# Output products of two attentions between their pairs of turned products, and moved steps around a mixture of eight

## The diff under test

It does three things in one kernel.

A. In both attentions, `through_o(b-4)`, `turn_back(b-3)` and `turn_o(b-2)` stand between pair 0 and pair 1 of the turned products instead of behind both. For b below 4, two idle products (one at b=3) are added behind `turn_tops(b+1)`, ahead of `scores(b+2)`.

B. Around the mixture of eight: two of the keys' products stand behind the first shared products; `k_rows_split(1, 3)` moves from DVE, where it stood ahead of `pick`, to POOL, where it stands ahead of the four `expert_rest`. At the mixture's end POOL's last sum is left to DVE (`add_product(12)`), `add_experts(0)` is done one step earlier, and the last `late` product of PE goes to bank 4 and no longer waits for the one before it to be read.

C. In instance 1 the quads of the queries are produced and split in the order 1, 2, 0, 3.

```diff
@@ turned_scores(b), PE
                     for pair in range(2):
+                        if pair == 1:
+                            if b >= 4:
+                                through_o(b - 4)
+                            if b >= 3:
+                                turn_back(b - 3)
+                            if b >= 2:
+                                turn_o(b - 2)
                         if pair == 0:
                             pe.wait_ge(a_taken, tb + b + 1)
@@ loop over b, PE
-                    if b >= 4:
-                        through_o(b - 4)
-                    if b >= 3:
-                        turn_back(b - 3)
-                    if b >= 2:
-                        turn_o(b - 2)
                     if b == 2 or b < 2 and inst == 1:
                         keep_warm((2, 2, 1)[b], bank[6])
                     if b + 1 < B:
                         turn_tops(b + 1)
+                    if b < 4:
+                        keep_warm((2, 2, 2, 1)[b], bank[score_bank(b + 2, 0)])
                     if b + 2 < B:
                         scores(b + 2)
@@ POOL, ahead of the mixture of eight
+            pool.wait_ge(a_k_raw, 12)
+            nc.gpsimd.tensor_scalar(far_round[:, 1, :].bitcast(f32r), k_raw(1, 3), rest_cols[:, K_REST - 1:K_REST],
+                                    None, ALU.mult).then_inc(a_k_round, 1)
+            pool.wait_ge(a_k_round, 5)
+            nc.gpsimd.tensor_tensor(k_rows[:, 3, 0:HALF], k_raw(1, 3), far_round[:, 1, :], ALU.subtract)\
+                .then_inc(a_k_rows, 1)
             for e in range(4):
                 expert_rest(e)
@@ POOL, steps of the mixture
-                    if k >= 3:
+                    if 3 <= k < 13:
                         pool.wait_ge(e_y, k // 2)
-                    if k < 15:
+                    if k < 13:
                         nc.gpsimd.tensor_tensor(cen[:, 0, :], cen[:, 0, :], wc[:, 0, :], ALU.add).then_inc(e_y, 1)
@@ PE, mixture
-            for n in range(4, 8):
-                k1_rows(n)
+            k1_rows(4)
+            k1_rows(5)
...
+                    if k == 1:
+                        k1_rows(6)
+                        k1_rows(7)
...
-                if (e, c) != (0, 0):
+                if (e, c) == (7, 1):
+                    pe.wait_ge(e_xs, 16)
+                elif (e, c) != (0, 0):
                     pe.wait_ge(e_v, 2 * e + c)
...
             norm_stats(i6, 0)
+            pe.wait_ge(e_v, 16)
             attn_v(1, 0, bank[4])
@@ DVE, mixture
-            k_rows_split(1, 3)
             pick()
...
-                if k == 14:
-                    dve.wait_ge(e_y, 7)
+                if k == 13:
+                    dve.wait_ge(e_y, 6)
                     add_experts(0)
+                    add_product(12)
@@ PE, ACT and DVE of instance 1
+        Q_ORDER = ((0, 1, 2, 3), (1, 2, 0, 3))
-            for n in range(4):
+            for n in Q_ORDER[1]:
                 q_rows_split(1, n)
```

## What the kernel has to compute

```python
x = x + tanh(g_xattn[0]) * L0_xattn(layernorm(x), ctx, mask)     # 16 heads of 8, keys padded
x = x + tanh(g_ffn[0])   * L0_moe(layernorm(x))                  # 16 experts
x = x + tanh(g_xattn[1]) * L1_xattn(...)
x = x + tanh(g_ffn[1])   * L1_ffn(...)
x = x + tanh(g_xattn[2]) * L2_xattn(...)
x = x + tanh(g_ffn[2])   * L2_ffn(layernorm(x))                  # 8 experts, the best 2 of each token
x = x + tanh(g_xattn[3]) * L3_xattn(layernorm(x), ctx, ctx)      # 16 heads of 8
x = x + tanh(g_ffn[3])   * L3_moe(layernorm(x))                  # 64 experts

def L3_xattn(q, k, v):                       # L0_xattn in the same form
    qp, kp, vp = q @ w_q.T + b_q, k @ w_k.T + b_k, v @ w_v.T + b_v
    a = softmax(heads(qp) @ heads(kp).T / sqrt(8))
    return (a @ heads(vp)) @ out_w.T + out_b

def L2_ffn(x):
    scores = softmax(x @ gate_w.T); top_vals, idx = top_k(scores, 2)
    for e in range(8):
        xs = x * weight of e
        h = silu(xs @ w1[e].T + b1[e])
        y += (h @ w2[e].T + b2[e]) * (xs @ w3[e].T + b3[e]) * (e is picked)
    return y + silu(x @ sw1.T) * (x @ sw2.T) @ sw3.T
```

## The kernel as it stood

| | us |
|---|---|
| median of 3 runs (553.42 to 555.39) | 554.67 |
| the profiled execution | 552.33 |
| its span | 550.5 |
| PE busy | 523.2 (95%) |
| DVE busy | 367.8 (67%) |
| ACT busy | 352.9 (64%) |
| POOL busy | 269.1 (49%) |

### Profiler output for the unedited kernel

One profiled execution on the slowest core, in us unless ns is written; L12 is line 12 of the kernel. 1 busy time (PEld: TensorE's weight loads), 2 busy tenths in 40 slices (PEclk: granted clock), 3 DMA queues, 4 the chain that ended last, 5 costly groups with the idle time before them and its releaser, 6 DMA issues.

```text
span 550.5 us, 10063 instructions
## 1 busy us (share of the span) xinstructions
PE 523.2 (95%) x3533; PEld 384.6 (70%) x3533; DVE 367.8 (67%) x700; ACT 352.9 (64%) x695; POOL 269.1 (49%) x251
## 2 busy tenths in 40 slices
PE   8998999999999989998889998999999999999997
PEld 5467767875647877776635555578787888888885
DVE  4899467567626467787675676797286666666665
ACT  3686767565664468888655755667666666666663
POOL 7299674860051000111025888200245888888884
PEclk9999999999999999999999999999999999999999
DMA  8400001710000000000000102000103656666641
GB/s 241 186 3 3 1 35 24 178 45 14 1 0 2 0 1 2 1 2 2 1 0 15 30 15 73 0 2 3 36 15 100 178 167 193 173 174 184 169 129 39
DMA packets 14849, 33.53 MB, mean 61 GB/s; under 512 B 2912, under 2 KB 8432, under 8 KB 14672
## 3 DMA queue, kind: packets, MB, share of 16 engines
q1 hardware_dynamic: 14800, 32.89, 20.9%
HBM read 32.03 MB, written 0.85 MB: 60 GB/s over the span
## 4 chain that ended last, share of the span: by engine, by line
PE 72%; DVE 12%; issue 7%; ACT 6%; POOL 2%; DMA 1%; SPq 0%; ACTq 0%; DVEq 0%; POOLq 0%
PE bank L997 9%; PE bank L998 9%; PE bank L999 9%; PE bank L855 3%; PE bank L701 3%; ACT wa L1603 3%; PE bank L707 3%; PE bank L1393 2%; PE bank L744 2%; PE bank L1267 2%; PE bank L1281 2%; PE bank L1256 2%; PE bank L1224 2%; DVE top_wide L1955 1%; PE bank L835 1%
## 5 line engine op out<-in xcount | busy, mean ns | idle before, releaser
L547 POOL TENSOR_TENSOR h_lo<-wc,h_hi 128x512 fp32r<-128x512 f32 x54 | 70.2, 1303 | 13.8 <-ACT h_hi L1663 13.5
L2193 DVE TENSOR_TENSOR wb<-arena,bank 128x512 f32<-128x512 f32 x64 | 44.0, 688 | 34.3 <-PE bank L999 34.2
L997 PE MATMUL bank<-xn_hi,w_hi 128*128 128x512 f32 x168 | 66.0, 393 | 0.9 <-DVE xn_lo L2204 0.5
L999 PE MATMUL bank<-xn_hi,w_lo 128*128 128x512 f32 x168 | 65.6, 390 | 0.0
L998 PE MATMUL bank<-xn_lo,w_hi 128*128 128x512 f32 x168 | 65.5, 390 | 0.0
L1663 ACT ACTIVATE h_hi<-wc 128x512 fp32r<-128x512 f32 x54 | 34.0, 632 | 37.9 <-DVE wc L2201 28.2
L539 POOL TENSOR_TENSOR w_lo<-ring,w_hi 128x384 fp32r<-128x384 f32 x42 | 42.6, 1016 | 7.4 <-ACT w_hi L1509 7.4
L547 POOL TENSOR_TENSOR h_lo<-arena,h_hi 128x512 fp32r<-128x512 f32 x26 | 33.7, 1296 | 21.2 <-ACT h_hi L1663 21.2
L645 POOL TENSOR_TENSOR x<-x,upd 128x128 f32 x7 | 5.6, 794 | 78.7 <-ACT upd L1519 78.7
L1955 DVE TENSOR_REDUCE top_wide<-bank 128x8 f32<-128x1024 f32 x32 | 37.6, 1217 | 1.3 <-PE bank L803 1.3
L1656 ACT ACTIVATE bank<-bank 128x512 f32<-128x512 f32 x64 | 37.2, 581 | 1.6 <-PE bank L999 1.6
(11 more groups left out here) (375 smaller groups left out, 1374.3 us busy)
## 6 DMA issues: line engine op xcount, KB each, us to landing
arena<-comb_rows SPq DMA_DIRECT2D x64, 256.0 KB, 4.1
ring<-in_experts SPq DMA_DIRECT2D x42, 192.0 KB, 2.4
ring<-in_experts SPq DMA_DIRECT2D x8, 256.0 KB, 3.2
mats<-in_mats SPq DMA_DIRECT2D x1, 1472.0 KB, 10.5
mats<-in_mats SPq DMA_DIRECT2D x1, 832.0 KB, 6.7
mats<-in_mats SPq DMA_DIRECT2D x2, 320.0 KB, 8.3
x<-in_x_t SPq DMA_DIRECT2D x1, 512.0 KB, 4.5
context<-in_ctx_t SPq DMA_DIRECT2D x1, 512.0 KB, 4.9
```

Source lines behind the costliest of these rows:

```text
L547: nc.gpsimd.tensor_tensor(h_lo[:, v % 3, :], hidden_of(v), h_hi[:, v % 3, :].bitcast(f32), ALU.subtract).then_inc(m_h_lo, 1)
L997: mm(out, w, x_, start=start, stop=False)
L999: return mm(out, w_rest, x_, start=False, stop=stop)
L2193: v.tensor_tensor(wb[:, c, :], pair_w[:, slot, c * HALF:c * HALF + HALF], bank[up][:, :], ALU.mult)\
```

## On the chip

| | before | after |
|---|---|---|
| median, us (4 runs each) | 555.03 | 559.62 |
| span of the profiled execution | 550.5 | 557.0 |
| PE busy | 523.2 | 532.0 |

What follows compares the result with a forecast made beforehand. It took a ring of waits across engines, 3.82 us per block, to bound the attention; +3.76 (attentions), +0.44 (idle products) and +0.75 (mixture's front) sum to +4.95, on 554.67 giving 559.6 us, range 556.3 to 561.9.

Runs made afterwards that it cites:

- run 11: Kernel before with POOL's four expert rests behind `pick` and two keys' products behind the first shared products, key split still on DVE: ratio 0.9983 (0.9968 to 0.9998).
- run 5: Kernel before with output steps between two halves of the turned products, each half two quads of all four heads: ratio 1.0141 (0.9989 to 1.0293).
- Run 10: Kernel before with only POOL's four expert rests moved behind `pick`, key split still on DVE: stage 73.56 us against 73.95.

## Looking back

### What to carry over

Before splitting a run of 32-row products on PE, look whether its parts share row groups: here two parts on different groups took 0.62 as one run, and 0.59 each with 128-row products between them. Where a step is moved ahead so that one waiter is served sooner, write down what the same waiter needs next; here the take needed turn_tops, and that went back by the whole pair. And work of POOL that nobody needs yet was better held here until DVE's two-input operations on the critical path were over: in run 11 four subtractions and two products in another place won 1.09 at the stage where the change lost 1.14.

### What was not expected of the hardware

Which of DVE and POOL is held up at one place can change between runs in which nothing was edited there. In the kernel before, DVE's sum late in the mixture went through and POOL's tokens' rest was stretched (DVE, then POOL):

```profile
323.66 0.75 DVE L2414 SCALAR_TENSOR_TENSOR x<-wc,tg,x 128x512 f32<-128x512 f32 x1
...
323.81 1.74 POOL L653 TENSOR_TENSOR xs_lo<-wa,xs_hi 128x512 fp32r<-128x512 f32 x1
```

In run 5 the same two met the other way round:

```profile
326.92 1.86 DVE L2415 SCALAR_TENSOR_TENSOR x<-wc,tg,x 128x512 f32<-128x512 f32 x1
...
326.94 1.30 POOL L653 TENSOR_TENSOR xs_lo<-wa,xs_hi 128x512 fp32r<-128x512 f32 x1
```

DVE lost 1.11 to POOL's 1.30, and the stage ended 0.49 later. Run 10 shows the same 1.86 there. In all three DVE's recorded start is the earlier one, by 0.15 in the kernel before and by 0.02 or 0.01 in runs 5 and 10; in the other eleven traces it is 0.11 to 0.15, and POOL is the one that is stretched. So about a tenth of a microsecond goes with the change. A difference of half a microsecond in this stage is thus no verdict unless the place is found where it arises.

And the array's row groups: eight 32-row products took 0.59 on two groups and 0.37 on four, and sixteen on four took 0.62.
